# Decoder layer on one core: per-head centring of the values, squares for the head variance, identity and bias inside the last product, softplus from |z|

## The diff under test

- Softplus of the two gates f and i is taken as max(z, 0) + log(1 + exp(-|z|)): |z|, exponential and logarithm are all on ScalarE, the cap on VectorE is gone for these two, and the bias goes into the maximum. The third gate keeps its cap.
- The values are centred per head before their product: TensorE multiplies the turned context by a 128x2 matrix of 1/64 (32 matmuls with two columns each per pair, in two new uses of the X banks), VectorE copies the means out, GpSimd subtracts them from the values in place.
- The head variance is the mean of the squares of the product's output: ScalarE squares it, one VectorE reduction sums it. The per-head moments and the subtraction of the mean are gone.
- The last product's weight holds the identity (the residual) and one bfloat16 matmul per tile adds the bias, so the bank holds the whole sum times 64; ScalarE copies it out (one copy per tile) and VectorE takes its statistics only. The addition on VectorE and the bias addition on GpSimd are gone; the floor of this layer norm is scaled by 64 squared.

```diff
...
+            def b_head_means(q, b, xb):
+
+                to, full = take_x(xb, "vm", b)
+                for u in range(HALVES):
+                    at = slice((b * HALVES + u) * P, (b * HALVES + u + 1) * P)
+                    for c in range(HP):
+                        col = slice((u * HP + c) * 2, (u * HP + c + 1) * 2)
+                        pe.matmul(to[:, col], ctxT_hi[:, c, at], head_mean[:, :], start=True, stop=False)
+                        mm = pe.matmul(to[:, col], ctxT_lo[:, c, at], head_mean[:, :], start=False, stop=True)
+                mm.then_inc(full, 1)
...
+                pe.matmul(to[:, c * P:(c + 1) * P], ident[:, :], ident[:, :], start=False, stop=False)
...
+                if part == 0:
+                    pe.matmul(to[:, :], pick[:, 0, :], ffnb_parts[:, :], start=True, stop=False)
+                pe.matmul(to[:, :], hi, w_hi[:, 3, part, :], start=False, stop=False)
                 pe.matmul(to[:, :], hi, w_lo[:, 3, part, :], start=False, stop=False)
...
+                to = soft[:, c % 2, n, :]
+                if n == 2:
+                    nc.scalar.activation(to, src[:, :], ACT.Exp, bias=bias[:, c:c + 1], scale=-1.0).then_inc(e_ready, 1)
+                else:
+                    nc.scalar.activation(to, src[:, :], ACT.Abs, bias=bias[:, c:c + 1]).then_inc(abs_ready, 1)
...
             def a_soft(q, c, n):
 
                 to = soft[:, c % 2, n, :]
-                act.wait_ge(e_capped, q * (3 * CH) + (3 * c + n + 1))
+                if n == 2:
+                    act.wait_ge(e_capped, q * CH + (c + 1))
+                else:
+                    act.wait_ge(abs_ready, q * (2 * CH) + (2 * c + n + 1))
+                    nc.scalar.activation(to, to, ACT.Exp, scale=-1.0).then_inc(eabs_ready, 1)
+                    act.wait_ge(eabs_ready, q * (2 * CH) + (2 * c + n + 1))
                 nc.scalar.activation(to, to, ACT.Ln, bias=1.0).then_inc(ln_ready, 1)
...
+            def b_square(q, b):
+
+                act.wait_ge(att_ready, q * GROUPS + (b + 1) * (NH // GROUP))
+                if not isinstance(q, int) or q + b > 0:
+                    act.wait_ge(y_ready, q * PAIR + b)
+                nc.scalar.activation(hn[:, :, :].rearrange("p u (c e) -> p (u c) e", c=HP), att[:, b, :, 1:1 + P],
+                                     ACT.Square).then_inc(square_ready, 1)
...
+            def f_take(q, t):
+
+                if t == 0 and (not isinstance(q, int) or q > 0):
+                    act.wait_ge(stored, q * 16)
+                act.wait_ge(ffn_full, q * TILES + (t + 1))
+                nc.scalar.activation(y3[:, t, :], Z[t % 2][:, :], ACT.Copy).then_inc(y3_done, 1)
...
-            def a_cap(q, c, n):
-
-                dve.wait_ge(e_ready, q * (3 * CH) + (3 * c + n + 1))
-                V.tensor_scalar(soft[:, c % 2, n, :], soft[:, c % 2, n, :], CAP, None, ALU.min).then_inc(e_capped, 1)
+            def a_cap(q, c):
+
+                dve.wait_ge(e_ready, q * CH + (c + 1))
+                V.tensor_scalar(soft[:, c % 2, 2, :], soft[:, c % 2, 2, :], CAP, None, ALU.min).then_inc(e_capped, 1)
...
-                src, bias, done = ((ps_f, neg_bf, sf_done), (ps_i, neg_bi, si_done), (ps_h, half_bh, g_done))[n]
+                src, done = ((ps_f, sf_done), (ps_i, si_done), (ps_h, g_done))[n]
...
-                V.scalar_tensor_tensor(out=to, in0=src[:, :], scalar=bias[:, c:c + 1], in1=soft[:, c % 2, n, :],
-                                       op0=ALU.add, op1=ALU.max).then_inc(done, 1)
+                if n == 2:
+                    V.scalar_tensor_tensor(out=to, in0=src[:, :], scalar=half_bh[:, c:c + 1], in1=soft[:, c % 2, n, :],
+                                           op0=ALU.add, op1=ALU.max).then_inc(done, 1)
+                else:
+                    V.scalar_tensor_tensor(out=to, in0=src[:, :], scalar=bias_in[:, n, c:c + 1], in1=soft[:, c % 2, n, :],
+                                           op0=ALU.max, op1=ALU.add).then_inc(done, 1)
...
+            def b_head_mean(q, b, xb):
+
+                src, full, free, n = x_bank(xb, "vm", b)
+                dve.wait_ge(full, n)
+                V.tensor_copy(v_mean[:, b, :, :], src[:, 0:HALVES * NH].rearrange("p (c e) -> p c e", e=2)).then_inc(free, 1)
...
-            def b_head_moments(q, b, g):
-
-                dve.wait_ge(att_ready, q * GROUPS + b * (NH // GROUP) + (g + 1))
-                for u in range(HALVES):
-                    for h in range(g * GROUP, (g + 1) * GROUP):
-                        outs = att[:, b, u * HP + h // 2, 1 + (h % 2) * DH:1 + (h % 2 + 1) * DH]
-                        last = V.bn_stats(att_st[:, b, u * NH + h, :], outs)
-                last.then_inc(moments_done, 1)
-
             def b_head_stats(q, b, steps):
 
-
-                dve.wait_ge(moments_done, q * GROUPS + (b + 1) * (NH // GROUP))
+                dve.wait_ge(square_ready, q * PAIR + (b + 1))
+                steps.mark(V.tensor_reduce(s_power[:, :], hn[:, :, :].rearrange("p u (c d) -> p (u c) d", d=DH),
+                                           mybir.AxisListType.X, ALU.add))
                 sums = att[:, b, :, 0:2 * VW:2 * VW - 1]
                 steps.mark(V.scalar_tensor_tensor(out=s_den[:, :].rearrange("p (c e) -> p c e", e=2), in0=sums, scalar=-1.0,
                                                   in1=sums, op0=ALU.mult, op1=ALU.max))
...
                 steps.done()
                 steps.mark(V.tensor_tensor(s_den[:, :], s_den[:, :], floor[:, b, :], ALU.max))
                 steps.done()
-                even, odd = att_st[:, b, :, 1], att_st[:, b, :, 4]
-                V.tensor_tensor(s_mean[:, :], even, odd, ALU.add)
-                V.tensor_tensor(s_diff[:, :], even, odd, ALU.subtract)
-                V.tensor_tensor(s_m2[:, :], att_st[:, b, :, 2], att_st[:, b, :, 5], ALU.add)
                 steps.mark(V.tensor_scalar(s_den[:, :], s_den[:, :], DEN_EPS, None, ALU.add))
                 steps.done()
-                V.reciprocal(s_rec[:, :], s_den[:, :])
-                V.tensor_scalar(s_mean[:, :], s_mean[:, :], 0.5, None, ALU.mult)
-                steps.mark(V.scalar_tensor_tensor(out=s_diff[:, :], in0=s_diff[:, :], scalar=0.25, in1=s_diff[:, :],
+                steps.mark(V.reciprocal(s_rec[:, :], s_den[:, :]))
+                steps.done()
+                steps.mark(V.scalar_tensor_tensor(out=s_var[:, :], in0=s_power[:, :], scalar=1.0 / DH, in1=s_rec[:, :],
                                                   op0=ALU.mult, op1=ALU.mult))
                 steps.done()
-                steps.mark(V.scalar_tensor_tensor(out=s_var[:, :], in0=s_m2[:, :], scalar=1.0 / DH, in1=s_diff[:, :],
-                                                  op0=ALU.mult, op1=ALU.add))
-                steps.done()
-                steps.mark(V.tensor_tensor(s_var[:, :], s_var[:, :], s_rec[:, :], ALU.mult))
-                steps.done()
                 V.tensor_tensor(s_var[:, :], s_var[:, :], s_rec[:, :], ALU.mult).then_inc(hvar_ready, 1)
 
             def b_head_norm(q, b, steps):
                 dve.wait_ge(hrstd_ready, q * PAIR + (b + 1))
-                if not isinstance(q, int) or q + b > 0:
-                    dve.wait_ge(y_ready, q * PAIR + b)
                 steps.mark(V.tensor_tensor(s_scale[:, :], s_rstd[:, :], s_rec[:, :], ALU.mult))
                 steps.done()
                 outs = att[:, b, :, 1:1 + P].rearrange("p c (e d) -> p c e d", d=DH)
                 to = hn[:, :, :].rearrange("p u (c e d) -> p (u c) e d", e=2, d=DH)
-                mean, scale = (s[:, :].rearrange("p (c e o) -> p c e o", e=2, o=1).to_broadcast([P, BH // 2, 2, DH])
-                               for s in (s_mean, s_scale))
-                steps.mark(V.tensor_tensor(to, outs, mean, ALU.subtract))
-                steps.done()
-                V.tensor_tensor(to, to, scale, ALU.mult).then_inc(hn_ready, 1)
+                scale = s_scale[:, :].rearrange("p (c e o) -> p c e o", e=2, o=1).to_broadcast([P, BH // 2, 2, DH])
...
-                dve.wait_ge(x2b_ready, q + 1 + (t // HALVES if apart else 0))
-                dve.wait_ge(ffn_full, q * TILES + (t + 1))
-                V.scalar_tensor_tensor(out=x2b[:, t, :], in0=Z[t % 2][:, :], scalar=1.0 / WSCALE, in1=x2b[:, t, :],
-                                       op0=ALU.mult, op1=ALU.add).then_inc(y3_done, 1)
                 dve.wait_ge(y3_done, q * TILES + (t + 1))
-                steps.mark(V.bn_stats(stats3[:, t, :], x2b[:, t, :]))
+                steps.mark(V.bn_stats(stats3[:, t, :], y3[:, t, :]))
                 tiles = tiles_of(t // HALVES if apart else None)
...
+            def v_centre(q, b, xb):
+
+                pool.wait_ge(ctxhi_ready, q * CH + CH)
+                bank, n = xb("vm", b)
+                pool.wait_ge(x_free[bank], n + 1)
+                at = ctx_v[:, 2 * b:2 * b + 2, :, 1:1 + P].rearrange("p t c (e d) -> p (t c) e d", d=DH)
```

(101 more changed lines are left out.)

79 lines of the change are left out of this document (32 added, 47 removed), and 1 row of the table X_ORDER.

## The computation

```python
# block 1: minLSTM in log space (W_f, W_i, W_h are 512x512)
f, i, h = x @ W_f.T + b_f, x @ W_i.T + b_i, x @ W_h.T + b_h
diff = softplus(-f) - softplus(-i)
log_f, log_i = -softplus(diff), -softplus(-diff)
hidden = exp(cumulative log-sum-exp form of the recurrence of exp(log_f) and exp(log_i + log_g(h)))
x = layernorm(x + hidden)

# block 2: mLSTM cross attention, 8 heads of 64; queries x, keys and values ctx
ig, fg = gates of [q, k, v]
log_D = cumsum differences of log_sigmoid(fg) + ig, causal
D = exp(log_D - max_log_D)
C = (q k^T / 8) * D
normalizer = max(|sum(C)|, exp(-max_log_D))
h = (C / (normalizer + 1e-6)) v
h = (h - mean(h)) / sqrt(var(h) + 1e-5) * norm_w        # mean and var over the 64 of a head
x = layernorm(x + h)

# block 3: one product with a low-rank part
x = layernorm(x + x @ (W + up_aux @ lora_up @ lora_down @ down_aux).T + b)
```

## Where the time went without the edit

| what | before |
|---|---|
| median of 3 runs | 1564.81 us (1563.73 to 1566.9) |
| profiled execution, its own time | 1564.58 us |
| span in its trace | 1562.5 us |
| TensorE matmul busy | 1307.9 us (84%) |
| VectorE busy | 1285.9 us (82%) |
| ScalarE busy | 934.0 us (60%) |
| GpSimd busy | 447.1 us (29%) |
| mean granted TensorE clock | 0.901 |
| chain that ended last | PE 52%, DVE 28%, issue 9%, ACT 7% |

### Profiler output for the unedited kernel

One profiled execution on the slowest core, in us unless ns is written; L12 is line 12 of the kernel. 1 busy time (PEld: TensorE's weight loads), 2 busy tenths in 40 slices (PEclk: granted clock), 3 DMA queues, 4 the chain that ended last, 5 costly groups with the idle time before them and its releaser, 6 DMA issues.

```text
span 1562.5 us, 25940 instructions
## 1 busy us (share of the span) xinstructions
PE 1307.9 (84%) x8328; PEld 811.3 (52%) x8328; DVE 1285.9 (82%) x3056; ACT 934.0 (60%) x2009; POOL 447.1 (29%) x442
## 2 busy tenths in 40 slices
PE   5898879788897988889798888979898897978684
PEld 3345546455554645556464555546455554645552
DVE  3667888878898887988889988889889898888666
ACT  3665565657576565756656675665657566565433
POOL 2102332313223232332423233242223324232322
PEclk8999998989899898999989998999889899899587
DMA  7010101111030111103012120301111030010101
GB/s 232 9 54 21 62 1 59 51 42 67 2 106 0 40 67 40 67 0 107 0 40 67 40 67 0 107 0 44 63 40 67 0 107 0 14 68 15 41 1 54
DMA packets 65643, 72.77 MB, mean 47 GB/s; under 512 B 5840, under 2 KB 38608, under 8 KB 65604
## 3 DMA queue, kind: packets, MB, share of 16 engines
q1 hardware_dynamic: 65604, 72.28, 14.0%
HBM read 55.50 MB, written 16.78 MB: 46 GB/s over the span
## 4 chain that ended last, share of the span: by engine, by line
PE 52%; DVE 28%; issue 9%; ACT 7%; DMA 2%; SPq 1%; POOL 1%; DVEq 0%; POOLq 0%; ACTq 0%
PE bank L542 7%; PE bank L543 7%; PE bank L544 7%; DVE m_parts L1429 3%; DVE soft L1331 3%; PE bank L677 3%; DVE neg_in L1358 3%; PE bank L679 3%; PE bank L678 3%; DVE x1T_lo L1391 2%; PE bank L716 2%; PE bank L717 2%; PE bank L718 2%; DVE hid L1363 2%; DVE xT_lo L1326 2%
## 5 line engine op out<-in xcount | busy, mean ns | idle before, releaser
L542 PE MATMUL bank<-xT_hi,w_hi 128*128 128x512 f16 x768 | 307.5, 400 | 3.8 <-DVE splus L1348 2.6
L543 PE MATMUL bank<-xT_lo,w_hi 128*128 128x512 f16 x768 | 306.9, 400 | 0.0
L544 PE MATMUL bank<-xT_hi,w_lo 128*128 128x512 f16 x768 | 305.8, 398 | 0.0
L1837 POOL TENSOR_SCALAR_AFFINE_SELECT dec<-dec 128x256 f32<-128x256 f32 x256 | 114.5, 473 | 422.7 <-ACT dec L1025 422.7
L1826 POOL TENSOR_TENSOR fgate<-splus 128x512 f32<-128x512 f32 x64 | 85.8, 1341 | 369.1 <-DVE splus L1348 238.8
L1454 DVE SCALAR_TENSOR_TENSOR wts<-bank,dec 128x384 f32<-128x384 f32 x256 | 137.0, 547 | 58.6 <-PE bank L658 52.1
L1023 ACT ACTIVATE dec<-bank,a_tok 128x256 f32<-128x256 f32 x256 | 122.2, 477 | 76.1 <-PE bank L642 75.6
L965 ACT ACTIVATE soft<-soft 128x512 f32<-128x512 f32 x192 | 118.3, 623 | 80.5 <-DVE soft L1331 80.5
L1854 POOL TENSOR_TENSOR hn<-hn,normw_bc 128x1024 f32<-128x1024 f32 x31 | 73.4, 2367 | 201.4 <-DVE hn L1507 201.4
L544 PEld LDWEIGHTS bank<-xT_hi,w_lo 128*128 128x128 f16 x768 | 78.3, 102 | 101.0 <-issue 17.8
L1331 DVE TENSOR_SCALAR soft<-soft 128x512 f32<-128x512 f32 x192 | 118.4, 623 | 10.5 <-ACT soft L958 10.3
(11 more groups left out here) (172 smaller groups left out, 3140.6 us busy)
## 6 DMA issues: line engine op xcount, KB each, us to landing
x_in<-in_x_dram SPq DMA_DIRECT2D x16, 1024.0 KB, 6.6
x_res<-in_x_dram SPq DMA_DIRECT2D x16, 1024.0 KB, 7.3
ctx_v<-in_ctx_dram SPq DMA_DIRECT2D x64, 256.0 KB, 3.3
out_dram<-x2b SPq DMA_DIRECT2D x15, 1024.0 KB, 6.0
x<-in_L_attn_W_f_dram SPq DMA_DIRECT2D x1, 1024.0 KB, 5.5
x2b<-in_L_attn_W_i_dram SPq DMA_DIRECT2D x1, 1024.0 KB, 9.9
hid<-in_L_attn_W_h_dram SPq DMA_DIRECT2D x1, 1024.0 KB, 13.1
x2b<-in_L_ffn_W_dram SPq DMA_DIRECT2D x1, 1024.0 KB, 8.2
```

Of the source, the lines that this page charges most:

```text
L542: pe.matmul(to[:, :], hi, xT_hi[:, part, :], start=(part == 0), stop=False)
L543: pe.matmul(to[:, :], hi, xT_lo[:, part, :], start=False, stop=False)
L544: mm = pe.matmul(to[:, :], lo, xT_hi[:, part, :], start=False, stop=(part == CH - 1))
```

## Forecast, written ahead of the run

VectorE's order was taken to bound the kernel as much as TensorE's work. Waits given back (7 to 8 us), less 3 and about 1, plus 1: about 4.5 us over 15 steps, 65 us, so 1500 us, range 1455 to 1550.

## Measured

The kernel now needs 6.8% more time.

The changed kernel takes 1672.31 us (median of 4 runs, 1668.56 to 1673.07) against 1564.27 us for the kernel before (median of 4). The ratio is 1.068, 95% interval 1.0654 to 1.0706: 108 us slower.

What follows compares the result with a forecast made beforehand.

Steps and rivals of the forecast that it cites:

- GpSimd's centrings could hold back the masks: GpSimd's two centrings ahead of the first masks delay the masked decays; each step loses 2 us, ending near 1590 us; slower 0.09.
- Twelve microseconds a step less work for VectorE gives back 7 to 8 of the 8.8 us that TensorE waits for it: VectorE loses 194 us in all, 12 us a step; 7 to 8 us of TensorE's waits come back on the path.
- The 8.8 us: TensorE's waits for VectorE in a step: 4.6 us ahead of the scores and 4.2 us ahead of the gate product.
- 79 us of caps: On VectorE, two of three caps go: 128 at 0.62 us each, 79 us.
- the half-clock stretch shorten and give 1 us: TensorE's half-clock stretch behind the first wait should shorten and give 1 us more a step.
- 3 us of TensorE's additions: TensorE's small matmuls (3.3 us a pair) and bias matmuls (0.9 us) take 3 us a step on the path.
- The guess of 10 us a step more: ScalarE's added exponentials, copies and squares cost 10 us a step, to some 67 us, still below the other engines.

## Looking back

### Why the prediction was wrong

**The main cause.** The forecast was 1500 us, faster by 4%; the kernel takes 1672 us, slower by 6.8%. GpSimd's two subtractions of the means (4.5 us a step) stand in its in-order program behind a gate difference that waits for the first scan of the step, and directly ahead of the first masks of the decays. Every weight and every score waits for those masks. With only these two subtractions moved ahead of that gate difference, the kernel took 1572.9 us, 1.0068 of the kernel before, in place of 1.068: nine tenths of the loss. With the subtractions cut to two columns in the bad place it took the same, 1572.8 us. And the kernel before, with one 4.5 us operation of its own moved into that place, took 1619.7 us, 3.7% more. The three together show the cause: it is the place and not the work.

**The size of it: 4.5 us became 6.8 us a step.** The masks were late by 4.5 us, and the rest of the step took 72.2 us in place of 70.1. TensorE ran short ahead of the scores (waits for the weights of 72 us in the span, 17 us with the subtractions moved), and its mean granted clock from the masks to the end of the step was 0.86 in place of 0.92. That these two follow from the late masks is shown by the move, which took both away; how the 2.1 us divide between them is not. The last 0.2 us lie ahead of the row maxima.

**"GpSimd's centrings could hold back the masks": named, but priced as a remote case.** The prediction told it as the strongest way to the other side, at 2 us a step, and gave slower a chance of 0.09. (Its sum does not come out either: 2 us and TensorE's 3 us over 15 steps are 75 us, or 1640 us; for 1590 us some 3 us a step of VectorE's time must come back.) What was missed is which wait GpSimd stands in before it gets there. The trace of the kernel before had it: GpSimd idle for 7.7 us ahead of its second gate difference, released by the scan, with the masks directly behind. What was put between those two, 4.5 us of subtractions here and the bias addition of 4.9 us in the other kernel, went onto the path. Nothing in GpSimd's 29% busy share tells that.

**"Twelve microseconds a step less work for VectorE gives back 7 to 8 of the 8.8 us that TensorE waits for it": wrong, and the step on which the gain stood.** VectorE did lose 189 us of busy time. But with the subtractions moved, a step took 92.2 us against 92.1 before, while VectorE was busy for 66 of them and no longer 79. With nothing but the two softplus caps left out of the kernel before, VectorE lost 53 us and the kernel 7 us, with TensorE's waits for VectorE as they were. So these waits are set by the order and by what runs beside, and in these runs hardly by the amount. Only the caps were taken out alone; the head moments (71 us) and the addition behind the last product (44 us) were not.

The 8.8 us were also read wrongly: they are the waits of a window of 100 us, with three waits ahead of the scores where a step of 92 us has two. A step has 2.5 us there and 4.2 us ahead of the gate product, 6.7 us. The other waits for VectorE, 4.5 us a step, were left out, among them 2.9 us ahead of the turning of x2 (44.7 us in the span). In sum TensorE waited 11.2 us a step for VectorE. With the subtractions moved it is 8.0 us, so 3.2 us did come back, but TensorE was busy 83.4 us of the step in place of 80.1, and this took all of it. Where the 3.2 us came from:

- The wait ahead of the turning of x2 is gone. It was set by GpSimd's bias addition, which held the negation of the row maxima ahead of the split of x2: in the kernel before with that addition only put later, and none of VectorE's work removed, 44.7 us of it became 3.5 us.
- The wait ahead of the scores (33.6 us in the span, 34.8 before) did not change. It ends with the split of x, which stands in VectorE's program behind a scan whose input comes down a chain on ScalarE. None of the removed operations lies between that scan and the split.
- The wait ahead of the gate product was 4.2 us and is 3.1 us, with the small matmuls of the means now in the same place. It ends with the split of x1. Ahead of it stand two caps that run while GpSimd scales and adds the head output. They take 1.54 and 2.56 us, where the same instructions alone take 0.42 us. Both caps are still there after the change. The lines of the changed kernel, VectorE and GpSimd at the same time:

```profile
596.70 1.54 DVE L1407 TENSOR_SCALAR fgate<-fgate 128x512 f32<-128x512 f32 x1
598.16 2.56 DVE L1403 TENSOR_SCALAR soft<-soft 128x512 f32<-128x512 f32 x1
```

```profile
595.60 2.36 POOL L1906 TENSOR_TENSOR hn<-hn,normw_bc 128x1024 f32<-128x1024 f32 x1 [10.98 <-DVE hn L1567]
598.03 2.40 POOL L1913 TENSOR_TENSOR x<-hn,x 128x1024 f32<-128x1024 f32 x1
```

Each cap ends 0.3 us after the GpSimd operation beside it (597.96 and 598.24 us, 600.43 and 600.72 us). The Trainium skill, SBUF — State Buffer, section "Who interferes with whom", says that VectorE in a two-port mode, or with two inputs in SBUF, and GpSimd take turns at a shared pair of ports for whole instructions. By that rule, the trace agrees: 0.42 against 2.56 us here, and two scans that stretch when the centring runs beside them (3.88 against 2.39 us).

**"79 us of caps": mis-sized.** 128 caps at the group's mean of 0.62 us were taken. That mean held some of 2.56 us that stayed. With 128 caps left out the group's sum fell from 118.4 to 57.7 us, 0.47 us each, and VectorE's busy time by 53 us.

**A gain that was not foreseen, and where it went.** GpSimd's bias addition ran beside the negation of the row maxima, which took 3.5 us in place of 0.29. With the addition gone this came back in full on the path, 3.2 us a step from the row maxima to the first mask. It was lost again just before: from the split of x1 to the row maxima a step now takes 12.1 us and not 8.7, as TensorE stays at its half clock for 10 us and not 4 us behind its wait (the stretch takes 11.9 us with the subtractions moved). The prediction had the half-clock stretch shorten and give 1 us; it grew. That is why the kernel with the subtractions moved stands at 92.2 us a step, and no better than before.

**"3 us of TensorE's additions": near in sum, for another reason.** The 32 small matmuls take 0.9 us, not 3.3 us; the 0.10 us had been read from eight other matmuls, of 16 columns. The rest of the price was the clock. With 2 matmuls in place of 32 in the changed kernel, the long half-clock stretch was gone, and the kernel took 1624.9 us, 4.0% over the kernel before in place of 6.8%. But with the subtractions moved as well, the same cut gave only 16 us, and the long stretch was there in most steps. In the changed kernel itself two early steps had the short stretch (9.3 and 8.9 us) with all the small matmuls. So what makes the clock come back late is left open: the small matmuls are neither needed for it nor enough. The two costs overlap, and their gains from the changed kernel (96 and 44 us by the ratios) must not be added.

**ScalarE.** The guess of 10 us a step more was right (57 to 66 us). Its share of the chain went from 7% to 13%, yet no run isolates it; with the subtractions moved, a step is as long as before in spite of it.

### What to carry to other kernels

When work moves to an engine with idle time, look up in the trace which wait that idle time is, and what stands behind the new work in its program: here 4.5 us of work cost nothing ahead of a 14 us wait, and 6.8 us a step behind it. Count the waits over exactly one step. Before counting removed work as gain, see whether it stands between the last release and the wait that it should shorten; 53 us of VectorE's work went for 7 us here. Take the duration of the very instructions that go, and not the mean of their group, where some of them run beside GpSimd.

### What the hardware showed

- TensorE's half clock (1.2 GHz) behind the same wait of 3 to 4 us lasted about 4 us in every regular step of one kernel and about 10 us in every regular step of another, with TensorE busy throughout; in a third, three long ones and a short one come in a round of four steps, and the step that ends with the short one is 2.3 us shorter. Within one kernel the same work took 8.9 us in one step and 12.1 us in every later regular step. A change of a few per cent in either direction can lie in this alone. The Trainium skill, TensorE: Matmul & The Clock Gate, section "What's actually happening", says that the clock has the two levels and follows how busy the engine has been. By that, the trace agrees on the two levels (0.50 and 1.00); but the engine was equally busy in the 4 us and in the 10 us stretches, so its busy time there does not tell them apart.
- One 4.5 us operation of GpSimd stretched a 0.29 us cast on VectorE to 3.5 us, and, put beside two scans instead, those from 2.4 to 6.5 us.
